# Six output offsets: from matrix products to broadcast loads with a centring on VectorE and GpSimd, with new instruction orders

## The chip, the cores and the metric

The kernel runs on 8 cores of one Trainium2 chip. Each core works on one sequence of 512 tokens with 128 channels; the weights are the same for all cores, and the cores don't talk to each other. The metric is the device time of the slowest core in microseconds (us), median of the runs. The program is one launch, with five engines on each core (TensorE, VectorE, ScalarE, GpSimd and SyncE; in the rows PE with its weight loads PEld, DVE, ACT, POOL and SP) that run their own instruction streams in order and wait for each other by semaphores.

## The reference

Four blocks follow each other, each added to the stream after a normalisation over the channels (mean off, divided by the standard deviation, no weights of its own):

```python
x = x + norm(linear_attention_stack(norm(x)))   # 6 layers
x = x + norm(spiking_mlp(norm(x)))
x = x + norm(state_space(norm(x)))              # by FFT of length 1024
x = x + norm(gated_shift_mlp(norm(x)))
```

A layer of the first block, which the change touches:

```python
xn = layernorm(x, ln1_w, ln1_b)
q, k, v = xn @ wq, xn @ wk, xn @ wv             # 8 heads of 16 channels
q = softmax over the 16 channels of a head;  k = softmax over the 512 tokens
context = k.T @ v  per head;   attn = q @ context
x = attn @ wo + bo + x
h = leaky(layernorm(x, ln2_w, ln2_b) @ w1);     x = h @ w2 + x
```

The output offset `bo` of a layer (128 numbers) is what the change computes in another way. In the third block the spectrum of the input is multiplied by the spectrum of a kernel: real part re*KRE - im*KIM, imaginary part re*KIM + im*KRB.

## The kernel before, in words

The sequence lies channels first, as 128 partitions by 512 tokens, in two halves of 256 tokens. An item i of the orders stands for layer i // 2, half i % 2; there are 12 of them. The stream XS is kept with its mean over the channels taken off: whatever is added to it (`wo`, `w2`, `bo`) is centred ahead of time, so that a layer norm needs the mean square alone (a product with MEAN, then Ln and Exp on ScalarE).

One layer goes over the engines like this, for each half: ScalarE squares XS (`square1`), TensorE sums (`variance1`), ScalarE makes the reciprocal root RS by Ln and Exp (`root1`), VectorE makes XN (`normal1`, L994) and, from the product `keys`, the scaled keys with their maximum (`keys_scale`, L982), GpSimd applies weight and offset of the norm (`affine`, XA, L640), TensorE makes queries and values, VectorE takes maximum, difference, sum and reciprocal of a head (`queries_max`, `queries_shift`, `queries_sum`, L1005 to L1016), ScalarE the exponentials and copies out of PSUM, GpSimd scales the queries (`queries_scale`, QN, L646), TensorE turns them (`queries_turn`). The context of both halves is masked (`masked`, L1020), multiplied with `wo` (`merge`) and scaled and offset on VectorE: MM = PSUM * GAIN + BM[l] (`merged`, L1030). Since the softmax of the queries sums to one in each of the 8 heads, the offset is carried as BM[l] = centred bo / 8 in every row of that matrix. `attend` multiplies the queries with MM, `residual1` (L1035) adds to XS, then come `variance2`, `root2`, the four `hidden` products, `scaled` (L1042), `leaky`, the four `second` products and `residual2` (L1047).

Beside this chain run: the folding of norm weights into weights on GpSimd (`fold_attention` for the keys, L603; `fold_first`, L607); the centring of `wo` and `w2` (`row_sums` on VectorE, L974; `centre` on GpSimd, L613 and L614); the hidden offsets (`hidden_bias_product` on TensorE, `bias_copy` on ScalarE); the exponents, powers and products of the third block's kernel (`exponents`, `coefficients`, `kernel_slices`, `kernel_copy`, `kernel_place`).

The six offsets come by a path of their own. `bo` lands on one partition (a DMA issued by ScalarE, L700). `offsets_turn` (L316) makes six columns of it by products with a contraction of one, `offsets_copy` copies them with a factor 1/8 (BOT), `output_bias(l)` (L322) multiplies the column, repeated to 128, with the centring matrix CENT, and `output_bias_copy(l)` (a ScalarE activation) copies the result to BM[l]. The semaphore bm_out counts these copies; `merged` waits for it, and so do the users of the PSUM bank pPREP.

In the third block `products(g)` (L1143 to L1146) and `spectra(g)` (L1151, L1153) run on VectorE for g = 0 and 1; the sum of the imaginary part for g = 0 is GpSimd's (`imaginary`, L668). TensorE's `inverse(2)`, `inverse(0)` wait for the first, `inverse(3)`, `inverse(1)` for the second; `back_even` and `back_odd` (L1159 to L1174) put the parts together, and `project_out` follows.

The order of each engine's instructions is written out by hand at the end of its block, as a long list of calls. `warm(n)` in TensorE's list are n products of zeros into a bank that nobody reads. SyncE issues all loads in one list: the input, layer 0 in two parts, the state parameters, layers 1 to 5, then the weights of the later blocks.

Of the kernel before, what the change touches and what calls it, by code (L numbers as in the profile page):

```python
# [9 lines left out]
ALU = mybir.AluOpType  # L10
# [92 lines left out]
def build(nc, x, layers, bo, dp, bins_, early, ssm, tail, out):  # L103
    ctx = ExitStack()
    with ctx:
# [6 lines left out]
        BO = sb("BO", LAYERS * P, rows=1)  # L112
# [27 lines left out]
        WSUM, BOT = sb("WSUM", 1 + FB), sb("BOT", LAYERS)  # L140
# [78 lines left out]
        def kernel_target(a, m):  # L219
# [3 lines left out]
            "bo_in early_in ssm_in late_in zero_set ones_set x_var x_ln x_rs x_cen xln_T xs_ready xc_T xc_ready "  # L223
            "k_f w1_f cb_ps bias_out wo_sum wo_c bo_T bo_c bm_ps bm_out "
# [5 lines left out]
            "t_sq t_var t_lv t_rs x1 fh_ps f_relu fh fy_ps ym spk cnt_ps x2 u_ps u_sum bands f_ps pr spectra imaginary inv_ps "  # L230
# [3 lines left out]
        s["x_in"] = [ctx.enter_context(nc.semaphore(f"x_in{h}")) for h in range(HALVES)]  # L234
        s["attn_in"] = ctx.enter_context(nc.semaphore("attn_in"))
# [14 lines left out]
        def _(sp):  # L250
# [16 lines left out]
        def _(pe):  # L267
# [30 lines left out]
            def input_centred_turn(h):  # L298
                pe.wait_ge(s["x_cen"], h + 1)
                if h == 0:  # L300
                    pe.wait_ge(s["bm_out"], 2)
                transposes(half(pPREP, h), half(XCT, h)).then_inc(s["xc_T"], 1)


            def hidden_bias_product(l, f):
                if f == 0:
                    weights_in(l)
                    if l == 0:
                        pe.wait_ge(s["bo_c"], 1)
                    if l:  # L310
                        pe.wait_ge(s["bm_out"], l)
                    if l == 2:
                        pe.wait_ge(s["xc_ready"], HALVES)
                mm(pPREP[:, f:f + 1], LAYER[l][:, W1 + f * P:W1 + (f + 1) * P], LAYER[l][:, LN + 3:LN + 4]).then_inc(s["cb_ps"], 1)

            def offsets_turn():  # L316
                pe.wait_ge(s["bo_in"], 16)
                for l in range(LAYERS):
                    last = mm(pPREP[:, l:l + 1], BO[0:1, l * P:(l + 1) * P], ONE[0:1, :])
                last.then_inc(s["bo_T"], 1)  # L320

            def output_bias(l):  # L322
                pe.wait_ge(s["bias_out"], l + 1)
                pe.wait_ge(s["bo_c"], 1)
                mm(pPREP[:, P:2 * P], BOT[:, l:l + 1].broadcast_to([P, P]), CENT).then_inc(s["bm_ps"], 1)

# [206 lines left out]

            start(); warm(1); warm(1); warm(1); input_turn(0); warm(1); warm(1); input_turn(1); warm(1); warm(1)
            warm(1); variance1(0); keys(0); variance1(1); keys(1); offsets_turn(); warm(1); queries(0); values(0)
            queries(1); values(1); weights_turn(0); weights_turn(1); hidden_bias_product(0, 0)
            hidden_bias_product(0, 1); hidden_bias_product(0, 2); hidden_bias_product(0, 3); context(0); context(1)
            output_bias(0); queries_turn(0); warm(1); merge(0); hidden_bias_product(1, 0); hidden_bias_product(1, 1)
            queries_turn(1); attend(0); hidden_bias_product(1, 2); hidden_bias_product(1, 3); attend(1); hidden(0, 0)
            hidden(0, 1); hidden(1, 0); variance2(0); variance2(1); hidden(1, 2); hidden(0, 2); hidden(0, 3)  # L540
            hidden(1, 1); hidden(1, 3); second(0, 0); second(0, 1); second(0, 2); second(0, 3); second(1, 0)
            second(1, 1); second(1, 2); second(1, 3); output_bias(1); variance1(2); keys(2); variance1(3); keys(3)
            input_centred_turn(0); input_centred_turn(1); warm(1); warm(1); warm(1); warm(1); queries(2); values(2)
            weights_turn(2); queries(3); values(3); weights_turn(3); hidden_bias_product(2, 0); context(2)
            hidden_bias_product(2, 1); context(3); hidden_bias_product(2, 2); hidden_bias_product(2, 3)
            queries_turn(2); merge(1); queries_turn(3); output_bias(2); attend(2); attend(3); warm(1); hidden(2, 0)
            hidden(2, 2); variance2(2); variance2(3); hidden(2, 1); hidden(2, 3); hidden(3, 0); hidden(3, 2)
            hidden(3, 1); hidden(3, 3); second(2, 0); second(2, 1); second(2, 2); second(2, 3); second(3, 0)
            second(3, 1); second(3, 2); second(3, 3); variance1(4); keys(4); keys(5); variance1(5)
            hidden_bias_product(3, 0); hidden_bias_product(3, 1); hidden_bias_product(3, 2); hidden_bias_product(3, 3)  # L550
            warm(1); warm(2); queries(4); values(4); values(5); queries(5); weights_turn(4); weights_turn(5)
            kernel_slices(0); context(4); context(5); kernel_slices(1); queries_turn(4); merge(2); output_bias(3)
            queries_turn(5); attend(4); attend(5); hidden(4, 0); hidden(4, 1); variance2(4); hidden(4, 2)
            hidden(4, 3); variance2(5); hidden(5, 2); hidden(5, 0); hidden(5, 1); hidden(5, 3); second(4, 0)
            second(4, 1); second(4, 2); second(4, 3); second(5, 0); second(5, 1); second(5, 2); second(5, 3)
            variance1(6); keys(6); variance1(7); keys(7); kernel_slices(2); kernel_slices(3); queries(6); values(6)
            weights_turn(6); queries(7); values(7); weights_turn(7); hidden_bias_product(4, 0)
            hidden_bias_product(4, 1); context(6); context(7); hidden_bias_product(4, 2); hidden_bias_product(4, 3)
            queries_turn(6); merge(3); output_bias(4); queries_turn(7); attend(6); attend(7); hidden(6, 0)
            hidden(6, 2); hidden(6, 1); variance2(6); variance2(7); hidden(7, 2); hidden(6, 3); hidden(7, 0)  # L560
            hidden(7, 1); hidden(7, 3); second(6, 0); second(6, 1); second(6, 2); second(6, 3); second(7, 0)
            second(7, 1); second(7, 2); second(7, 3); hidden_bias_product(5, 0); variance1(8); keys(8); variance1(9)
            keys(9); kernel_slices(4); kernel_slices(5); queries(8); values(8); weights_turn(8); queries(9)
            weights_turn(9); values(9); hidden_bias_product(5, 1); context(8); hidden_bias_product(5, 2); context(9)
            hidden_bias_product(5, 3); queries_turn(8); merge(4); output_bias(5); queries_turn(9); attend(8)
            attend(9); hidden(8, 0); hidden(8, 2); variance2(8); variance2(9); hidden(8, 1); hidden(8, 3)
# [781 lines left out]
```

## Time and profile before

| | |
|---|---|
| runs | 167.17 and 167.24 us, median 167.21 |
| profiled execution | 167.15 us, span of the slowest core (core 7) 165.0 us, so 2.15 us lie around the span |
| spans of the 8 cores | 164.3 to 165.0 us |
| granted TensorE clock | 1.000 on seven cores, 0.998 on core 7 |
| busy, core 7 | TensorE 155.3 us (94%), ScalarE 106.3, VectorE 101.5, GpSimd 43.0 |
| the chain that ended last | TensorE 62%, "issue" 22%, VectorE 9%, ScalarE 3%, GpSimd 2% |

The span runs from the first to the last instruction. Busy time of TensorE counts the products of zeros as well, and ends of matmuls are modelled, so 94% does not mean that it has no room. The span falls into the load and the first norm (to about 9 us), six layers of some 18 us each (to 119.6 us), the spiking block (to about 134 us), the spectra and the third block (to about 153 us) and the last block.

### The profile page before, as it was taken

Reading aid. Unit: us, or ns where it says so; the run is one execution under the profiler, and the core shown is the slowest. Engines: PE = TensorE matmul, PEld = TensorE weight load, DVE = VectorE, ACT = ScalarE, POOL = GpSimd, SP = SyncE. Lnnn points to the kernel's source line nnn. Section 1 sums busy time; section 2 is a strip of 40 time slices with the busy share of each in tenths; the row PEclk is TensorE's granted clock in tenths of the full one; section 3 lists DMA queues with packets and bytes.
Section 4 is the critical chain, followed back from the end, with each engine's and each line's share of the span. In section 5 each row is a group of like instructions: output and inputs, shape, how many; then the busy total and the mean of one; then the engine's idle time right before and its main releaser. Section 6 shows DMA issues by size and latency. Waiting matters only on the chain.

```text
span 165.0 us, 2930 instructions; the slowest of 8 cores (164.3 to 165.0 us)
## 1 busy us (share of the span) xinstructions
PE 155.3 (94%) x959; PEld 124.9 (76%) x959; DVE 101.5 (62%) x336; ACT 106.3 (64%) x306; POOL 43.0 (26%) x77
## 2 busy tenths in 40 slices
PE   7999999999999999999999999989999998879991
PEld 2479888897888787878888687858788787755670
DVE  0658566673647563773757474966848566878263
ACT  3377489969957487757866597739769571023681
POOL 1015992375916142330014211320000000600000
PEclk9999999999999999999999999999999999999999
DMA  4899999600000000000000000000000000000002
GB/s 142 178 298 315 336 358 335 147 1 4 0 0 2 4 0 0 2 0 4 2 0 0 4 0 0 0 0 4 2 0 2 0 4 0 0 0 0 4 0 64
DMA packets 2691, 9.12 MB, mean 55 GB/s; under 512 B 242, under 2 KB 1651, under 8 KB 2548
## 3 DMA queue, kind: packets, MB, share of 16 engines
q1 hardware_dynamic: 2530, 8.67, 17.7%
q10 hardware_dynamic: 146, 0.27, 0.5%
q8 instruction: 8, 0.13, 0.3%
q14 instruction: 7, 0.06, 0.1%
HBM read 8.67 MB, written 0.26 MB: 54 GB/s over the span
## 4 chain that ended last, share of the span: by engine, by line
PE 62%; issue 22%; DVE 9%; ACT 3%; POOL 2%; DVEq 0%; POOLq 0%
PE PS L269 58%; PE PS L273 4%; POOL QN L646 1%; DVE IST L1179 1%; ACT E L691 1%; DVE XS L1035 1%; DVE QD L1010 1%; DVE QMX L1005 1%; DVE MM L1030 1%; POOL E L668 1%; DVE XS L1047 1%; ACT LV L691 1%; ACT RS L691 1%; ACT SQ L691 1%; DVE QSM L1015 0%
## 5 line engine op out<-in xcount | busy, mean ns | idle before, releaser
L269 PE MATMUL PS<-XS,W1F 128*128 128x256 f32 x96 | 23.4, 383 | 0.7 <-DVE XS L1035 0.7
L269 PE MATMUL PS<-HL,LAYER 128*128 128x256 f32 x96 | 22.0, 379 | 0.0
L269 PEld LDWEIGHTS PS<-XS,W1F 128*128 128x128 f32 x96 | 17.7, 190 | 5.0 <-issue 2.6
L269 PEld LDWEIGHTS PS<-HL,LAYER 128*128 128x128 f32 x96 | 18.2, 190 | 2.6
L269 PE MATMUL PS<-ZERO 128*128 128x512 bf16 x57 | 17.1, 441 | 1.2 <-DVE ZERO L946 1.2
L269 PE MATMUL PS<-SQ,MEAN 128*128 128x256 f32 x60 | 17.6, 389 | 0.2
L691 ACT ACTIVATE SQ<-XS 128x256 f32<-128x256 f32 x26 | 10.6, 413 | 8.5 <-DVE XS L1047 4.9
L691 ACT ACTIVATE LV<-PS,EPSC 128x256 f32<-128x256 f32 x28 | 13.2, 470 | 4.5 <-PE PS L269 4.4
L640 POOL TENSOR_SCALAR XA<-XN,LAYER 128x256 f32<-128x256 f32 x12 | 6.6, 553 | 35.1 <-DVE XN L994 35.1
L269 PE MATMUL PS<-LAYER,XA 128*128 128x128 f32 x96 | 13.5, 284 | 0.0
L691 ACT ACTIVATE RS<-LV 128x256 f32<-128x256 f32 x30 | 12.5, 417 | 1.0
L269 PEld LDWEIGHTS PS<-SQ,MEAN 128*128 128x128 f32 x60 | 10.6, 190 | 3.3 <-ACT SQ L691 2.0
L269 PEld LDWEIGHTS PS<-LAYER,XA 128*128 128x128 f32 x96 | 11.9, 191 | 1.5 <-POOL XA L640 1.2
L269 PEld LDWEIGHTS PS<-ZERO 128*128 128x128 bf16 x57 | 6.2, 112 | 8.2 <-issue 3.9
L1042 DVE TENSOR_TENSOR QD<-PS,RS 128x256 f32<-128x256 f32 x12 | 5.1, 422 | 9.9 <-ACT RS L691 9.6
L1047 DVE TENSOR_TENSOR XS<-PS,XS 128x256 f32<-128x256 f32 x12 | 5.1, 424 | 7.6 <-PE PS L269 7.4
L646 POOL TENSOR_TENSOR QN<-QE,QRC 128x256 f32<-128x256 f32 x12 | 7.4, 620 | 8.4 <-DVE QRC L1016 8.2
L668 POOL TENSOR_TENSOR E<-E 128x256 f32<-128x256 f32 x1 | 1.0, 964 | 32.6 <-DVE E L1146 32.6
L994 DVE TENSOR_TENSOR XN<-XS,RS 128x256 f32<-128x256 f32 x12 | 5.2, 436 | 6.7 <-ACT RS L691 6.6
L691 ACT ACTIVATE EK<-KN,NM 128x256 f32<-128x256 f32 x12 | 6.0, 500 | 3.9 <-DVE NM L989 3.9
L694 ACT ACTIVATE QS<-PS 128x256 f32<-128x256 f32 x12 | 4.6, 384 | 5.7 <-PE PS L273 5.7
L614 POOL TENSOR_TENSOR LAYER<-LAYER,WSUM 128x640 f32<-128x640 f32 x6 | 7.5, 1255 | 0.5
(198 smaller groups left out, 341.6 us busy)
## 6 DMA issues: line engine op xcount, KB each, us to landing
LAYER<-in_layers SPq DMA_DIRECT2D x5, 770.0 KB, 13.4
LATE<-in_tail SPq DMA_DIRECT2D x1, 3137.5 KB, 25.0
LAYER<-in_layers SPq DMA_DIRECT2D x1, 576.0 KB, 7.4
XIN<-in_x SPq DMA_DIRECT2D x2, 128.0 KB, 3.5
CONST<-in_early ACTq DMA_DIRECT2D x1, 256.0 KB, 3.4
out<-QE SPq DMA_DIRECT2D x2, 128.0 KB, 1.9
LAYER<-in_layers SPq DMA_DIRECT2D x1, 194.0 KB, 3.8
STATE<-in_ssm SPq DMA_DIRECT2D x1, 128.0 KB
```

The costliest lines, as they stand in the source:

```text
L269: return nc.tensor.matmul(o, l, r, start=start, stop=stop, skip_group_check=True)
L273: last = nc.tensor.transpose(tile(o, j), tile(i, j), ID)
L614: tt(tiles(weights), tiles(weights), WSUM[:, 0:blocks].unsqueeze(2).broadcast_to([P, blocks, P]), ALU.subtract).then_inc(s["wo_c"], 1)
L640: ts(half(XA, h), half(XN, h), LAYER[l][:, LN:LN + 1], LAYER[l][:, LN + 1:LN + 2], ALU.mult, ALU.add).then_inc(s["xa"], 1)
L646: tt(heads(half(QN, h)), heads(half(QE, h)), QRC[:, a].unsqueeze(2).broadcast_to([P, TILES * HEADS // 2, DH]), ALU.mult).then_inc(s["q_nrm ...
L668: tt(im, im, blocks(PR, g), ALU.add).then_inc(s["imaginary"], 1)
L691: return nc.scalar.activation(o, i, f, **k)
L694: return nc.scalar.activation(o, i, ACT.Copy)
L994: tt(half(XN, h), half(XS, h), half(RS[0], h), ALU.mult).then_inc(s["xn"], 1)
L1005: nc.vector.tensor_reduce(QMX[:, head_columns(h)], heads(left(C[h])), AX.X, ALU.max).then_inc(s["q_max"], 1)
L1042: tt(half(HB[f], h), hidden_part(h, f), half(RS[1], h), ALU.mult).then_inc(s["hb"], 1)
L1047: tt(half(XS, h), left(A[h]), half(XS, h), ALU.add).then_inc(s["resid2"], 1)
```

## The change

The offsets no longer go over TensorE and ScalarE. Two DMAs on SyncE's queue load `bo` to all 128 partitions: layer 0's row of 128 numbers (64 KB in all) ahead of layer 1's weights, the five other rows (320 KB) behind them. VectorE sums each row (`offset_sums`, one reduction for layer 0, one for the rest), GpSimd divides by 128 (`offset_means`) and writes BM[l] = (bo - mean) / 8 (`output_bias`, one instruction for each layer). The products, copies and waits of the old path go; what waited for bm_out to use the bank pPREP now waits for bias_out. The sum for the imaginary part at g = 0 moves from GpSimd to VectorE. All five engines' lists get a new order. The helpers:

```diff
-        BO = sb("BO", LAYERS * P, rows=1)
+        BO = sb("BO", LAYERS * P)
...
-        WSUM, BOT = sb("WSUM", 1 + FB), sb("BOT", LAYERS)
+        WSUM, BOSUM = sb("WSUM", 1 + FB), sb("BOSUM", LAYERS)
...
             sp.dma_start(DP[:, :], dp).then_inc(s["ssm_in"], 16)
+            sp.dma_start(BO[:, 0:P], bo[:, 0:P].broadcast_to([P, P])).then_inc(s["bo_in"][0], 16)
             for l in range(1, LAYERS):
                 sp.dma_start(LAYER[l][:, :], layers[l]).then_inc(s["w_in"][l], 16)
+                if l == 1:
+                    sp.dma_start(BO[:, P:], bo[:, P:].broadcast_to([P, (LAYERS - 1) * P])).then_inc(s["bo_in"][1], 16)
...
-            def offsets_turn():
-                pe.wait_ge(s["bo_in"], 16)
-                for l in range(LAYERS):
-                    last = mm(pPREP[:, l:l + 1], BO[0:1, l * P:(l + 1) * P], ONE[0:1, :])
-                last.then_inc(s["bo_T"], 1)
-
-            def output_bias(l):
-                pe.wait_ge(s["bias_out"], l + 1)
-                pe.wait_ge(s["bo_c"], 1)
-                mm(pPREP[:, P:2 * P], BOT[:, l:l + 1].broadcast_to([P, P]), CENT).then_inc(s["bm_ps"], 1)
...
             def inverse(blk):
                 pe.wait_ge(s["spectra"], blk % 2 + 1)
-                if blk % 2 == 0:
-                    pe.wait_ge(s["imaginary"], 1)
...
+            def offset_means(part):
+                pool.wait_ge(s["bo_sum"], part + 1)
+                first, end = ((0, 1), (1, LAYERS))[part]
+                part_done(ts(BOSUM[:, first:end], BOSUM[:, first:end], 1.0 / P, 0.0, ALU.mult, ALU.add))
+
+            def output_bias(l):
+                ts(BM[l][:, :], BO[:, l * P:(l + 1) * P], BOSUM[:, l:l + 1], 1.0 / HEADS, ALU.subtract, ALU.mult).then_inc(s["bm_out"], 1)
...
-            def imaginary(g):
-                pool.wait_ge(s["pr"], g + 1)
-                im = blocks(YF[:, SEQ:2 * SEQ], g)
-                tt(im, im, blocks(PR, g), ALU.add).then_inc(s["imaginary"], 1)
...
-                act.dma_start(BO[:, :], bo).then_inc(s["bo_in"], 16)
...
-            def offsets_copy():
-                act.wait_ge(s["bo_T"], 1)
-                activation(BOT[:, :], pPREP[:, 0:LAYERS], ACT.Copy, scale=1.0 / HEADS).then_inc(s["bo_c"], 1)
-
-            def output_bias_copy(l):
-                act.wait_ge(s["bm_ps"], l + 1)
-                copy(BM[l][:, :], pPREP[:, P:2 * P]).then_inc(s["bm_out"], 1)
...
+            def offset_sums(part):
+                dve.wait_ge(s["bo_in"][part], 16)
+                first, end = ((0, 1), (1, LAYERS))[part]
+                nc.vector.tensor_reduce(BOSUM[:, first:end], tiles(BO[:, first * P:end * P]), AX.X, ALU.add).then_inc(s["bo_sum"], 1)
...
-                last = tt(re, re, blocks(PI, g), ALU.subtract)
-                if g:
-                    last = tt(im, im, blocks(PR, g), ALU.add)
-                last.then_inc(s["spectra"], 1)
+                tt(re, re, blocks(PI, g), ALU.subtract)
+                tt(im, im, blocks(PR, g), ALU.add).then_inc(s["spectra"], 1)
```

The first three layers of the lists (GpSimd's whole) and the parts of the last blocks that differ, new order only; [] marks what stands where in the old one:

```
TensorE, layer 0
variance1(0) variance1(1) keys(0) keys(1) hidden_bias_product(0, 0..3) queries(0) values(0) weights_turn(0) queries(1) weights_turn(1) values(1)
warm warm context(0) context(1) hidden_bias_product(1, 0..1) queries_turn(0) merge(0) hidden_bias_product(1, 2..3) queries_turn(1) attend(0) attend(1) hidden(0, 0) ...
[old: variance1(0) keys(0) variance1(1) keys(1) offsets_turn warm queries(0) values(0) queries(1) values(1) weights_turn(0) weights_turn(1)
 hidden_bias_product(0, 0..3) context(0) context(1) output_bias(0) queries_turn(0) warm merge(0) hidden_bias_product(1, 0..1) queries_turn(1)
 attend(0) hidden_bias_product(1, 2..3) attend(1) hidden(0, 0) ...]
TensorE, layer 2
hidden_bias_product(3, 0) warm x3 kernel_slices(0) queries(4) values(4) queries(5) weights_turn(4) values(5) weights_turn(5) kernel_slices(1)
context(4) context(5) queries_turn(4) hidden_bias_product(3, 1..2) merge(2) queries_turn(5) attend(4) attend(5) hidden_bias_product(3, 3) hidden(4, 0) ...
[old: hidden_bias_product(3, 0..3) warm x3 queries(4) values(4) values(5) queries(5) weights_turn(4) weights_turn(5) kernel_slices(0)
 context(4) context(5) kernel_slices(1) queries_turn(4) merge(2) output_bias(3) queries_turn(5) attend(4) attend(5) hidden(4, 0) ...]
TensorE, third block
spectrum(5) spectrum(6) stream_turn(0) stream_turn(1) spectrum(7) spectrum(8) transform(0) transform(1) inverse(2) inverse(0) inverse(3) inverse(1)
warm(6) offset_product(1) offset_product(0) project_out(0) project_out(1) warm x18
[old: stream_turn(0) stream_turn(1) behind transform(1); no warm between inverse(1) and offset_product(1)]
VectorE, layer 0
normal1(0) keys_scale(0) keys_scale(1) normal1(1) offset_sums(0) queries_max(0) queries_shift(0) queries_max(1) gains(0) queries_shift(1)
queries_sum(0) queries_sum(1) masked(0) row_sums(1, 0) merged(0) offset_sums(1) residual1(0) residual1(1) decay() scaled(0, 0) ...
[old: normal1(0) keys_scale(0) normal1(1) keys_scale(1) decay() queries_max(0) ... masked(0) merged(0) residual1(0) residual1(1) row_sums(1, 0..1) ...]
GpSimd
constants fold_attention(0) fold_first(0) affine(0) affine(1) offset_means(0) joint_sum(0) output_bias(0) centre(0) queries_scale(0..1)
fold_first(1) fold_attention(1) centre(1) exponents(0..2) offset_means(1) affine(2..3) output_bias(1) joint_sum(1) queries_scale(2..3)
exponents(3) coefficients(0..1) fold_attention(2) output_bias(2..4) fold_first(2..3) centre(2) affine(4..5) joint_sum(2) queries_scale(4..5)
fold_first(4) fold_attention(3) affine(6..7) fold_first(5) joint_sum(3) centre(3) queries_scale(6..7) fold_attention(4) affine(8..9)
fold_attention(5) joint_sum(4) centre(4) queries_scale(8..9) output_bias(5) centre(5) affine(10..11) joint_sum(5) queries_scale(10..11)
mixed_weights centre(6)
[old: coefficients(0..1) fold_attention(2..5) affine(4..5) joint_sum(2) centre(2) queries_scale(4..5) centre(3) centre(4) affine(6..7) joint_sum(3) queries_scale(6..7) ...]
ScalarE, layer 0
root1(0) root1(1) keys_exp(0) keys_exp(1) values_copy(0) queries_exp(0) weights_copy(0) weights_copy(1) values_copy(1) queries_exp(1) bias_copy(0) ...
[old: root1(1) offsets_copy() decay() keys_exp(0) keys_exp(1) values_copy(0) queries_exp(0) values_copy(1) weights_copy(0) weights_copy(1) queries_exp(1)
 bias_copy(0) output_bias_copy(0) ...]
```

## Rows read from the trace of the kernel before

**Rows 1.** The page of the profile: the chain that ended last, shares by engine.

```profile
PE 62%; issue 22%; DVE 9%; ACT 3%; POOL 2%; DVEq 0%; POOLq 0%
```

**Rows 2.** Timeline (start us, us, engine, line, operation, [idle before]), VectorE, layers 0 to 2.

```profile
27.90 0.42 DVE L1047 TENSOR_TENSOR XS<-PS,XS 128x256 f32<-128x256 f32 x1 [0.52 <-PE PS L269]
...
36.22 0.35 DVE L1030 SCALAR_TENSOR_TENSOR MM<-PS,GAIN,BM 128x128 f32<-128x128 f32 x1 [0.75 <-PE PS L269]
...
45.98 0.42 DVE L1047 TENSOR_TENSOR XS<-PS,XS 128x256 f32<-128x256 f32 x1 [1.30 <-PE PS L269]
...
54.71 0.35 DVE L1030 SCALAR_TENSOR_TENSOR MM<-PS,GAIN,BM 128x128 f32<-128x128 f32 x1 [0.93 <-PE PS L269]
```

**Rows 3.** Timeline, layer 0, and one row of layer 1 for comparison.

```profile
9.67 0.88 DVE L974 TENSOR_REDUCE WSUM<-LAYER 128x2 f32<-128x256 f32 x2 [2.61 <-DMA LAYER<-in_layers]
...
11.17 1.50 PE L269 MATMUL PS<-ONE,BO 1*128 1x1 f32 x12
...
11.35 0.42 ACT L691 ACTIVATE RS<-LV 128x256 f32<-128x256 f32 x1
...
18.11 0.35 DVE L1030 SCALAR_TENSOR_TENSOR MM<-PS,GAIN,BM 128x128 f32<-128x128 f32 x1 [0.69 <-PE PS L269]
...
19.26 0.42 DVE L1035 TENSOR_TENSOR XS<-PS,XS 128x256 f32<-128x256 f32 x1 [0.79 <-PE PS L269]
...
30.07 0.42 ACT L691 ACTIVATE RS<-LV 128x256 f32<-128x256 f32 x1
```

**Rows 4.** Instructions grouped by line and shape (xcount | busy us, mean ns), whole span.

```profile
L614 POOL TENSOR_TENSOR LAYER<-LAYER,WSUM 128x640 f32<-128x640 f32 x6 | 7.5, 1255 | 0.5
...
L607 POOL TENSOR_SCALAR W1F<-LAYER 128x512 f32<-128x512 f32 x6 | 4.1, 688 | 0.0
...
L974 DVE TENSOR_REDUCE WSUM<-LAYER 128x3 f32<-128x384 f32 x6 | 3.3, 545 | 0.0
...
L603 POOL TENSOR_SCALAR KF<-LAYER 128x128 f32<-128x128 f32 x6 | 2.1, 365 | 4.4 <-DMA LAYER<-in_layers 4.4
...
L613 POOL TENSOR_SCALAR WSUM<-WSUM 128x5 f32<-128x5 f32 x6 | 1.2, 200 | 8.9 <-DVE WSUM L974 8.9
```

**Rows 5.** Windows: stretch and its length, busy us of each engine, clock, DMA share, GB/s.

```profile
0.70:7.20 6.50, 6.01 (x15) 2.10 (x16) 2.77 (x13) 2.59 (x6) 0.85 (x7) 1.00 0.67 159
7.20:12.60 5.40, 5.40 (x34) 4.11 (x33) 2.45 (x7) 3.21 (x8) 0.60 (x2) 1.00 0.99 297
```

**Rows 6.** Timeline of GpSimd, layers 2 and 3.

```profile
44.03 1.40 POOL L603 TENSOR_SCALAR KF<-LAYER 128x128 f32<-128x128 f32 x4
48.30 0.55 POOL L640 TENSOR_SCALAR XA<-XN,LAYER 128x256 f32<-128x256 f32 x1 [2.87 <-DVE XN L994]
...
68.38 0.56 POOL L640 TENSOR_SCALAR XA<-XN,LAYER 128x256 f32<-128x256 f32 x1 [1.03 <-DVE XN L994]
...
71.32 1.27 POOL L646 TENSOR_TENSOR QN<-QE,QRC 128x256 f32<-128x256 f32 x2 [2.05 <-DVE QRC L1016]
```

**Rows 7.** Timeline of the third block.

```profile
141.33 0.42 DVE L1151 TENSOR_TENSOR E<-E 128x256 f32<-128x256 f32 x1
...
141.38 0.96 POOL L668 TENSOR_TENSOR E<-E 128x256 f32<-128x256 f32 x1 [32.62 <-DVE E L1146]
...
141.68 0.41 DVE L1143 TENSOR_TENSOR E<-PS,KRE 128x256 f32<-128x256 f32 x1
...
142.49 3.69 PE L269 MATMUL PS<-LATE,E 128*128 128x256 f32 x16 [0.42 <-POOL E L668]
...
143.12 0.54 DVE L1151 TENSOR_TENSOR E<-E 128x256 f32<-128x256 f32 x1
...
146.01 1.03 PE L269 MATMUL PS<-CONST,LATE 128*128 128x256 f32 x4
...
148.08 1.16 PE L269 MATMUL PS<-LATE,E 128*128 128x128 f32 x8 [1.04 <-DVE E L1172]
...
149.07 4.05 PE L269 MATMUL PS<-ZERO 128*128 128x512 bf16 x18
```

More of the change, by code:

```diff
@@ L532, in gated_centre @@
                 last.then_inc(s["gc_ps"], 1)
[L534 to L553, printed above, removed]
@@ L554, in _ @@
-            hidden(4, 3); variance2(5); hidden(5, 2); hidden(5, 0); hidden(5, 1); hidden(5, 3); second(4, 0)
+            start(); warm(1); warm(1); warm(1); input_turn(0); input_turn(1); warm(1); warm(1); warm(1); variance1(0)
+            variance1(1); keys(0); keys(1); hidden_bias_product(0, 0); hidden_bias_product(0, 1)
+            hidden_bias_product(0, 2); hidden_bias_product(0, 3); queries(0); values(0); weights_turn(0); queries(1)
+            weights_turn(1); values(1); warm(1); warm(1); context(0); context(1); hidden_bias_product(1, 0)
@@ new lines, in _ @@
+            second(2, 3); second(3, 0); second(3, 1); second(3, 2); second(3, 3); variance1(4); keys(4); keys(5)
+            variance1(5); hidden_bias_product(3, 0); warm(1); warm(2); kernel_slices(0); queries(4); values(4)
+            queries(5); weights_turn(4); values(5); weights_turn(5); kernel_slices(1); context(4); context(5)
+            queries_turn(4); hidden_bias_product(3, 1); hidden_bias_product(3, 2); merge(2); queries_turn(5)
+            attend(4); attend(5); hidden_bias_product(3, 3); hidden(4, 0); hidden(4, 2); variance2(4); variance2(5)
@@ L564, in _ @@
-            weights_turn(9); values(9); hidden_bias_product(5, 1); context(8); hidden_bias_product(5, 2); context(9)
-            hidden_bias_product(5, 3); queries_turn(8); merge(4); output_bias(5); queries_turn(9); attend(8)
-            attend(9); hidden(8, 0); hidden(8, 2); variance2(8); variance2(9); hidden(8, 1); hidden(8, 3)
-            hidden(9, 0); hidden(9, 2); hidden(9, 1); second(8, 0); second(8, 1); hidden(9, 3); second(8, 2)
-            second(8, 3); second(9, 0); second(9, 1); second(9, 2); second(9, 3); keys(10); variance1(10)
@@ L584, in _ @@
[L584 to L585 removed]
+            weights_turn(6); queries(7); values(7); weights_turn(7); hidden_bias_product(4, 0); context(6)
+            hidden_bias_product(4, 1); context(7); hidden_bias_product(4, 2); hidden_bias_product(4, 3)
+            queries_turn(6); merge(3); hidden_bias_product(5, 0); hidden_bias_product(5, 1); queries_turn(7)
@@ new lines, in _ @@
+            queries_turn(9); hidden_bias_product(5, 3); attend(8); attend(9); hidden(8, 0); hidden(9, 0); variance2(8)
+            hidden(8, 1); variance2(9); hidden(8, 2); hidden(8, 3); hidden(9, 2); hidden(9, 1); hidden(9, 3)
+            second(8, 0); second(8, 1); second(8, 2); second(8, 3); second(9, 0); second(9, 1); second(9, 2)
+            second(9, 3); variance1(10); keys(10); variance1(11); keys(11); kernel_slices(6); kernel_slices(7)
+            queries(10); values(10); weights_turn(10); queries(11); weights_turn(11); values(11); context(10)
```

207 lines of the change are left out of this document (106 added, 101 removed).

## The prediction

> **What bounds the kernel now.** I read the page first, for the chain that ended last: TensorE holds 62% of it, VectorE 9%, GpSimd 2% [rows 1]. TensorE's share is its in-order stream, in which each layer has two kinds of stretch. From MM to the end of the layer TensorE runs attend, hidden, variance and second products back to back. In front of MM a dependent chain over all five engines sets the pace, and TensorE's place in it is partly filled with products of zeros. So I read next, in the timeline, when the stream XS is ready (end of the second `residual2`) and when MM starts. Layer 0 ends at 27.90 + 0.42 = 28.32, layer 1 at 46.40; MM of layer 1 starts at 36.22, that of layer 2 at 54.71 [rows 2]. From XS to MM, layer 1 needs 7.90 us and layer 2 needs 8.31. From MM to the next XS layer 1 needs 46.40 - 36.22 = 10.18, and the change takes nothing out of that stretch. What can be gained lies in front of MM, in layers 0 and 2, and in the third block. Layers 1, 3, 4 and 5 keep their order in front of MM but for work that stands in gaps.
>
> **The old offset path in layer 0.** The six products of `offsets_turn` hold TensorE from 11.17 for 1.50 us [rows 3] and push the first queries back; in front of MM VectorE makes XN of the second half ahead of the keys' maximum. Layer 0 needs from the end of its second RS (11.35 + 0.42 = 11.77) to MM 18.11 - 11.77 = 6.34 us. Layer 1, whose order has no such products and takes the maximum first, needs from 30.07 + 0.42 = 30.49 to 36.22, that is 5.73 [rows 2, 3]. The change gives layer 0 the order of layer 1. I take the difference, 0.6 us. Bounds: nothing, if another link holds layer 0 (it has GpSimd's centring in front of the scaling of the queries, which layer 1 lacks), and 0.95 by stepping through the new lists with the durations of the old timeline, which puts MM at about 17.15. In the other layers `output_bias` and its copy stand beside the chain: between `merge` and `attend` TensorE waits for MM in any case. I give them nothing.
>
> **The new path.** VectorE gets two reductions. The nearest row is 0.545 us for three blocks of 128 columns [rows 4]; by blocks, five are 0.91, and one lies between 0 and 0.545; I take 0.28 for it. The one for layer 0 stands ahead of `queries_max`, where VectorE waits for the queries anyway. The other stands between MM and `residual1(0)`, where VectorE is idle for 0.79 [rows 3]: 0 to 0.12 late, I take 0.05. If the cover were gone, both together would cost 1.2 us.
>
> GpSimd gets two small divisions (0.20 each) and six centrings in the form of the key folding (128x128, one pointer scalar, two operations: 0.365) [rows 4]. Where they stand decides. In layer 2 GpSimd is free of its long kernel products at 44.03 [rows 6]. Now a folding (0.35), three centrings (3 x 0.35), two foldings of the hidden weights (2 x 0.69) and `centre(2)` (0.20 + 1.26, and 0.5 / 6 = 0.08 idle between) come before `affine(4)`: 0.35 + 1.05 + 1.38 + 1.54 = 4.32, so it is free at 48.35, and XA started at 48.30 in the old trace [rows 4, 6]. Queued behind are `affine(4)`, with it queries(4) and all of layer 2. I take 0.05; if each centring took the 0.55 of XA, it would be 0.65. In layer 3 `fold_first(5)`, the sum of the keys and `centre(3)` now stand between XA and the scaling of the queries: 68.38 + 0.56 + 0.69 + 0.20 + 1.54 = 71.37, against 71.32 [rows 4, 6]: 0.05 again. In layer 0 two foldings moved ahead wait for their weights in slack; centring and `centre(0)` end before the query sums in my stepping.
>
> On this the row shows one thing more: the same VectorE subtraction takes 0.42 us at 141.33 and 0.54 at 143.12, when GpSimd is at work on the mixed weights [rows 7]. The Trainium skill (GPSIMD Engine Reference, section 8, Key points) says that GpSimd shares its SBUF interfaces with VectorE and contends with VectorE instructions that have two SBUF inputs. By this rule, XN of layer 2, which will lie beside `centre(2)`, would be 0.12 later as an estimate; the trace agrees in size.
>
> DMA. The two loads go on SyncE's queue behind layer 0 and cost it two issues; the queue is never late for its users. 159 GB/s for 6.50 us is 1.03 MB by 7.20, then 297 GB/s [rows 5]. Input (256 KB), constants (256) and layer 0 (770) are 1.31 MB, so read by 8.15; with 1.5 us more until VectorE's wait for layer 0 ended (9.67, [rows 3]) the offset row of layer 0, 192 KB later with the state parameters, lands at about 10.3. `offset_sums(0)` is due at 12.6 by the stepping. Layer 1's weights come at about 13, first wanted at 15.7; everything behind shifts by 384 KB, 1.3 us, with far more slack. So nothing, and up to a few us if the load lands out of this order.
>
> **Layer 2.** The new list starts `queries(5)` ahead of `values(5)`, moves the first eight kernel products into the wait for XA, and hidden offsets behind the merge. The chain is then like layer 1's: 8.31 - 7.90 = 0.41 [rows 2]. I take 0.4, between 0 and 0.6.
>
> **Third block.** GpSimd's sum of 0.96 us (141.38 to 142.34, products from 142.49) leaves the path [rows 7]. In its place VectorE adds one sum of 0.35 (141.33 to the next start 141.68). `inverse(2)` can start at about 142.15, 0.34 earlier. But what ends last is then VectorE's second half: `products(1)` begins 0.35 later, its difference starts at 143.12 + 0.35 = 143.47 and its sum at 143.82, and that ends at 144.24, so `inverse(3)` starts at 144.29. In the old trace it starts after eight of the inverse's sixteen passes; these take (146.01 - 142.49) / 16 = 0.22 each, so at 144.25. The inverse ends 0.05 later, not earlier. Then six products of zeros now stand ahead of the offset products. They take 4.05 / 18 = 0.22 each, 1.3 in all; with the offset products' four passes (0.88) TensorE is free at 146.01 + 0.05 + 2.18 = 148.24, where `project_out` started at 148.08 on VectorE's word [rows 7]. So the block is 0.15 longer. Bounds: 0.3 shorter, if VectorE's second half keeps its old time, and 0.3 longer. The last block's new order leaves `gate(1)` fourth on TensorE, and the final exponentials where they were: nothing.
>
> **Sum.** -0.6 (layer 0) + 0.05 (second reduction) - 0.4 (layer 2) + 0.1 (GpSimd, layers 2 and 3) + 0.15 (third block) = -0.7 us. The profiled execution took 167.15 (2.15 around its span), the median of the runs is 167.21; so 166.45 by the execution and 166.5 by the median. I take the lower of the two, rounded down, 166.4, since the stepping through layer 0 gave more than the comparison of layers.
>
> **Rivals.**
> (a) More gain: layer 0 gives its 0.95, layer 2 its 0.6, the third block 0.2. For it: the stepping, and the waits of TensorE in front of MM. Against: GpSimd's list has no slack at two places. 167.2 - 1.75 = 165.5. Chance 0.17.
> (b) No gain: GpSimd's centrings and foldings take XA's 0.55 rather than 0.365, so `affine(4)` waits 0.65, layer 2 gains nothing, and the third block takes its 0.3 while layer 0 gives 0.3 to 0.6. For it: the places with 0.05 to spare [rows 6]; against: the same instruction form ran four times in 1.40. 166.9 to 167.4. Chance 0.22.
> (c) Slower: the offset row's load lands late. `offset_sums(0)` waits for it with `queries_max(0)` and everything of VectorE's list behind it, so each us is a us of the total. The deciding point is a landing at about 13.3, where the gain of 0.7 is used up. If it lands with layer 1's weights or a little behind, at 14 to 15, the time is 167.9 to 168.9; with layer 3's, at about 18.3 (3.87 MB up to there: 7.20 + 2.84 / 0.297 + 1.5), about 172.2. For it: the DMA engines are busy 0.99 from 7.20 on [rows 5] and 128 rows of 512 bytes are small pieces. Against: its place in the queue. Chance 0.07.
> (d) The old path was hidden all along (what replaces it is as long): within 0.2 of 167.2. I count it with (b).
>
> **How the numbers follow.** Forecast (165.9 to 166.9) 0.54, (a) 0.17, (b) with (d) 0.22, (c) 0.07. The range reaches down over (a) to 165.3 and up over (b) to 167.5; (c) and the outermost of (a) are left out. A change of 2% (3.3 us) is about what a measurement of this kernel can tell from none. Faster by more would need twice the bound of (a): 0.03. Slower by more is the far end of (c): 0.03. Within 2%: 0.94.
>
> **What would show it.** Right: MM of layer 0 near 17.5, XS to MM of layer 2 near 7.9, `inverse(3)` waiting for VectorE's last sum with TensorE idle ahead of it, `project_out` waiting for nothing, no wait of VectorE for `in_bo`. Wrong: a VectorE wait for that DMA; XA of layer 2 later than 0.2 after XN; layer 0 unchanged in length.

## The result, and the profile after

The changed kernel takes 169.69 us (median, 169.2 to 170.52) against 167.31 of the kernel before beside it: ratio 1.0126, 95% interval 1.0096 to 1.0157. It is slower by 1.3%, where 0.5% faster was forecast. The profiled execution took 169.58 us, with a span of 167.8 us on core 1 (before: 165.0). Some executions of every kernel fall into a slower state, in which the cores of one die show a lower granted clock; all ratios (of means) and medians here and below leave them out.

First the timeline of VectorE, rows that answer to [rows 2] and [rows 3]:

```profile
17.40 0.35 DVE L1013 SCALAR_TENSOR_TENSOR MM<-PS,GAIN,BM 128x128 f32<-128x128 f32 x1 [0.67 <-PE PS L273]
17.67 0.81 DVE L959 TENSOR_REDUCE BOSUM<-BO 128x5 f32<-128x640 f32 x1
...
27.16 0.42 DVE L1030 TENSOR_TENSOR XS<-PS,XS 128x256 f32<-128x256 f32 x1 [1.30 <-PE PS L273]
35.49 0.35 DVE L1013 SCALAR_TENSOR_TENSOR MM<-PS,GAIN,BM 128x128 f32<-128x128 f32 x1 [0.35 <-PE PS L273]
...
45.26 0.42 DVE L1030 TENSOR_TENSOR XS<-PS,XS 128x256 f32<-128x256 f32 x1 [1.30 <-PE PS L273]
46.97 0.43 DVE L977 TENSOR_TENSOR XN<-XS,RS 128x256 f32<-128x256 f32 x1 [1.29 <-ACT RS L681]
...
47.94 1.14 DVE L977 TENSOR_TENSOR XN<-XS,RS 128x256 f32<-128x256 f32 x1 [0.20 <-ACT RS L681]
...
54.78 0.35 DVE L1013 SCALAR_TENSOR_TENSOR MM<-PS,GAIN,BM 128x128 f32<-128x128 f32 x1 [0.63 <-PE PS L273]
```

MM of layer 0 starts at 17.40 instead of 18.11. That is not yet a gain of layer 0, as the forecast counted it from the end of the second RS:

```profile
10.12 0.88 DVE L952 TENSOR_REDUCE WSUM<-LAYER 128x2 f32<-128x256 f32 x2 [2.92 <-DMA LAYER<-in_layers]
...
10.61 0.42 ACT L681 ACTIVATE RS<-LV 128x256 f32<-128x256 f32 x1
...
13.73 0.72 POOL L609 TENSOR_SCALAR BM<-BO,BOSUM 128x128 f32<-128x128 f32 x1
...
14.71 1.25 POOL L600 TENSOR_TENSOR LAYER<-LAYER,WSUM 128x640 f32<-128x640 f32 x1
15.93 1.20 POOL L640 TENSOR_TENSOR QN<-QE,QRC 128x256 f32<-128x256 f32 x2
```

That RS ends at 11.03 here and at 11.77 in [rows 3], so MM is early because the first norm was. From RS to MM this core needs 6.37 us, where it was 6.34: VectorE waited for layer 0's weights until 10.12, and its first XN came 0.7 us after the first RS. On the four of the 8 cores where these weights hold nothing up, it is 5.96 to 5.98, a gain of 0.4. On all of them GpSimd goes from the centred offset (BM) over `centre(0)` to the scaling of the queries (QN) without a pause.

Layer 1 needs from XS to MM 35.49 - 27.58 = 7.91, as before. Layer 2 loses: 54.78 - 45.68 = 9.10, where before it was 8.31 and 7.9 was forecast. The second XN of that layer takes 1.14 us instead of 0.46. GpSimd's timeline, which answers to [rows 6], and the group of its new instruction show why:

```profile
43.27 0.40 POOL L589 TENSOR_SCALAR KF<-LAYER 128x128 f32<-128x128 f32 x1
43.61 2.13 POOL L609 TENSOR_SCALAR BM<-BO,BOSUM 128x128 f32<-128x128 f32 x3
45.69 1.39 POOL L593 TENSOR_SCALAR W1F<-LAYER 128x512 f32<-128x512 f32 x2
47.02 0.44 POOL L599 TENSOR_SCALAR WSUM<-WSUM 128x5 f32<-128x5 f32 x1
47.54 1.25 POOL L600 TENSOR_TENSOR LAYER<-LAYER,WSUM 128x640 f32<-128x640 f32 x1
48.79 1.25 POOL L634 TENSOR_SCALAR XA<-XN,LAYER 128x256 f32<-128x256 f32 x2
```
```profile
L609 POOL TENSOR_SCALAR BM<-BO,BOSUM 128x128 f32<-128x128 f32 x6 | 4.3, 730 | 0.0
```

A centred offset takes 0.73 us, not 0.365. `centre(2)` (47.54) therefore starts after XN, and the affines (XA) behind it at 48.79: 0.49 later than before, in a timeline that is 0.7 earlier.

Still, all this is 0.4 us at the end: the stores are issued at 162.35 instead of 161.95. The rest lies behind them, where the prediction had costed nothing. SyncE's list and waits:

```profile
162.35 1.11 SPq L267 DMA_DIRECT2D out<-QE  x2
```
```profile
SPq L105 <- DMA out<-QE: 3.9, 1, 3.9
```

Before, the last of these waits lasted 1.6 us. From the first store's issue to the end of the span it is 5.45 us instead of 3.05, and around the span it is 1.8 instead of 2.15; with the 0.4 that makes the 2.4 us between the two profiled executions. The DMA queues (packets, MB, share of 16 engines) say what is different; the stretches are 163 to 164, 164 to 165 and 166 to 167 us of the changed kernel:

```profile
q1 hardware_dynamic: 284, 0.14, 44.7%
...
q1 hardware_dynamic: 252, 0.12, 40.0%
q14 instruction: 1, 0.01, 15.2%
...
q1 hardware_dynamic: 8, 0.00, 1.2%
```

The output is 544 packets. 536 of them have gone by 165, and then 8 more come after 166. Between them stands one packet of instructions (8 KB). It takes 15.2% of 16 engines' microsecond, 2.4 us. Packet by packet, the first of the 8 late ones ends 0.02 us after the packet of instructions, on each of the 8 cores. In the kernel before, all 544 were through at 164.2, and the same kind of packet came at 166.6, after the span:

```profile
q14 instruction: 1, 0.01, 3.2%
```

That is 0.5 us; such packets take 0.3 to 0.6 us elsewhere in these two traces. So I had two losses to explain: layer 2, and the end.

### The profile page after: what moved, and what is told of

Read it like the earlier page. It is cut to its first block, busy times and chain, and to the rows that moved or that the text cites. A ratio compares the mean times of both kernels' runs of the same rounds, so it can differ in the third digit from the quotient of the medians.

```text
span 167.8 us, 2879 instructions; the slowest of 8 cores (166.8 to 167.8 us)
## 1 busy us (share of the span) xinstructions
PE 153.7 (92%) x935; PEld 121.7 (73%) x935; DVE 103.9 (62%) x339; ACT 105.8 (63%) x299; POOL 46.1 (27%) x84
## 4 chain that ended last, share of the span: by engine, by line
PE 58%; DVE 14%; POOL 10%; ACT 6%; DMA 5%; issue 3%; SPq 1%; DVEq 0%; POOLq 0%
PE PS L273 54%; DMA LAYER<-in_layers 5%; PE PS L277 4%; POOL E L622 3%; POOL LAYER L600 2%; POOL BM L609 2%; ACT E L681 2%; ACT SQ L681 1%; POOL QN L640 1%; DVE XS L1030 1%; DVE IST L1160 1%; POOL W1F L593 1%; POOL XA L634 1%; DVE WSUM L952 1%; DVE MM L1013 1%
## 5 line engine op out<-in xcount | busy, mean ns | idle before, releaser
L273 PE MATMUL PS<-ZERO 128*128 128x512 bf16 x57 | 16.5, 430 | 1.2 <-DVE ZERO L924 1.2
L273 PE MATMUL PS<-LAYER,XA 128*128 128x128 f32 x96 | 14.3, 286 | 1.7 <-POOL XA L634 1.7
L977 DVE TENSOR_TENSOR XN<-XS,RS 128x256 f32<-128x256 f32 x12 | 5.8, 479 | 4.4 <-ACT RS L681 4.4
L273 PE MATMUL PS<-ET,VS 128*128 128x128 f32 x48 | 7.6, 288 | 0.1
```

Source lines behind the costliest of these rows:

```text
L273: return nc.tensor.matmul(o, l, r, start=start, stop=stop, skip_group_check=True)
L977: tt(half(XN, h), half(XS, h), half(RS[0], h), ALU.mult).then_inc(s["xn"], 1)
```

## The experiments

Ratios are to the kernel before, run on the same chip beside each run, where it took 167.06 to 167.12 us. By its ratio the changed kernel would take 169.2 there (168.7 to 169.7 by the interval). That is an estimate, as it was not run there itself; the first two edits of it below, which mend nothing, took 168.9, so I give what an edit takes off as counted from 168.9 and from 169.2.

**What draws the instruction packet, or is it something else?** Three candidates: SyncE's list (two loads longer), VectorE's list (three instructions longer), or the products of zeros that are gone from the end of TensorE's list, after which the granted clock falls to its lower level of 1.2 GHz ahead of the landing.

Two loads more on SyncE, before:

```diff
+ sp.dma_start(SPARE[:, 0:P], bo[:, 0:P].broadcast_to([P, P])).then_inc(s["stored"], 16)
...
+ sp.dma_start(SPARE[:, P:], bo[:, P:].broadcast_to([P, (LAYERS - 1) * P])).then_inc(s["stored"], 16)
```

> The kernel before, with two loads more on SyncE's list at the places of the changed kernel's (64 KB and 320 KB of output offsets into a tile that nothing reads; SyncE's last wait counts them). Theory F (the last 8 KB instruction packet falls among the output's packets because SyncE's list is two instructions longer): the packet stands near 164 us instead of 166, takes over 1.5 us, the last output packets land some 2 us later, and the time is 169.0 to 169.8. Theory V (it is VectorE's list, longer by three, that draws the packet): the packet stays at 166, 167.2 to 167.6. Theory C (the products of zeros that are gone from the end, and with them the granted clock, set the landing): 167.2 to 167.6, as TensorE's list is untouched.

Measured: 167.12 us, ratio 1.0013 (0.9988 to 1.0039), last packet behind the span. SyncE's list does not draw it, and the loads' own 384 KB cost nothing. One of the ten executions, the profiled one, took 169.16, but not by the packet: its core 6 is some 3 us behind the others from the first norm on (span 167.0, the others 163.7 to 165.0), and on all 8 cores the packet comes 1.6 us after the span.

Three instructions more on VectorE, before:

```diff
  nc.vector.memset(ZERO[:, :], 0.0).then_inc(s["zero_set"], 1)
+ for n in range(3):
+     nc.vector.memset(SPARE[:, n:n + 1], 0.0)
```

> The kernel before, with three memsets of 128x1 more at the head of VectorE's list, where it waits for the input. Theory F (SyncE's list): 167.2 to 167.6, last instruction packet at 166. Theory V (VectorE's list, three longer in the changed kernel): packet near 164, 169.0 to 169.8. Theory C: 167.2 to 167.6.

Measured: 168.42 us, ratio 1.0074 (1.0053 to 1.0096). Its DMA rows for 162 to 163, 163 to 164, 164 to 165 and 165 to 166 us:

```profile
q1 hardware_dynamic: 159, 0.08, 26.1%
...
q1 hardware_dynamic: 377, 0.18, 58.1%
q14 instruction: 1, 0.01, 10.3%
...
q1 hardware_dynamic: 1, 0.00, 0.1%
...
q1 hardware_dynamic: 7, 0.00, 1.1%
```

Three 128x1 memsets, in a place where VectorE only waits for the input, make the kernel 1.2 us slower: the packet is among the stores, and on this core the last 7 or 8 output packets come over a microsecond behind the others. Less than the 169.0 that I expected: the packet took 10.3% (1.65 us) here, not 2.4, and 0.3 to 1.75 on the other cores.

The products of zeros back at the end of the changed kernel:

```diff
- value(0); value(1); gated_centre(0); gated_centre(1); warm(1)
+ value(0); value(1); warm(1); warm(1); gated_centre(0); gated_centre(1); warm(4); warm(1)
```

> The changed kernel, with the products of zeros at the end as before (two ahead of the last centring, five behind it, against one). Theory C (granted clock at the end): the clock stays at the upper level to 164 and the time falls to 167.2 to 167.8. Theories F and V: the last instruction packet stays at 164 and the time at 169.4 to 169.9.

Measured: 168.85 us, ratio 1.0112 (1.0090 to 1.0133), no change that can be told. The windows (length, busy us of PE, PEld, DVE, ACT and POOL, granted clock, DMA share, GB/s) of the changed kernel and of this one:

```profile
164.00:165.00 1.00, 0.00 (x0) 0.00 (x0) 0.00 (x0) 0.00 (x0) 0.00 (x0) 0.50 0.55 130
```
```profile
164.00:165.00 1.00, 0.00 (x0) 0.00 (x0) 0.00 (x0) 0.00 (x0) 0.00 (x0) 1.00 0.50 136
```

The clock is restored (1.00 instead of 0.50) and the output moves no faster. The clock is a bystander here.

SyncE's list of the changed kernel brought back to its old length, two small loads going to ScalarE's start and ahead of its `square1(2)`:

```diff
- sp.dma_start(DP[:, :], dp).then_inc(s["ssm_in"], 16)
- sp.dma_start(BIN[:, :], bins_.broadcast_to([P, P])).then_inc(s["late_in"], 16)
...
+ act.dma_start(DP[:, :], dp).then_inc(s["ssm_in"], 16)
...
+ act.dma_start(BIN[:, :], bins_.broadcast_to([P, P])).then_inc(s["late_in"], 16)
```

> The changed kernel, with two of SyncE's small loads (the skip weights' row, 0.5 KB, and the bins, 64 KB) issued by ScalarE instead: SyncE's list is as long as before, ScalarE's two longer. Theory F: the last instruction packet moves behind the stores (166 or later), output issue to landing is 1.9 us again, and the time is 167.2 to 167.8. Theories V and C: 169.4 to 169.9.

Measured: 168.86 us, ratio 1.0107 (1.0086 to 1.0127), the packet still among the stores. Nothing comes back. My first favourite, SyncE, is out from both sides.

**Moving the packet.** If its place in VectorE's list decides, 24 instructions more must draw it ahead of the stores and take the loss away. The same loop with 24 memsets, in the changed kernel:

> The changed kernel, with 24 memsets of 128x1 at the head of VectorE's list, where it waits for the input. Theory V (the last 8 KB instruction packet is drawn by a place in VectorE's list): 24 instructions more draw it 24 instructions sooner, ahead of the stores (155 to 161 us); no output packet stands behind it, output issue to landing is 1.9 us again, and the time is that of before plus the 0.4 us by which the stores are issued later: 167.2 to 167.9. Rival (any longer list of VectorE makes the end slower): 169 or more.

Measured: 167.41 us, ratio 1.0019 (1.0009 to 1.0029): 1.5 to 1.8 us off for a list that is 24 instructions longer. The packet stands between 151 and 153 us, with no other transfer around it, and SyncE's last wait is 1.4 us:

```profile
q14 instruction: 1, 0.01, 1.6%
```
```profile
SPq L105 <- DMA out<-QE: 1.4, 1, 1.4
```

The packet came earlier than the 155 to 161 that I gave. The same loop in the kernel before:

> The kernel before, with 24 memsets of 128x1 at the head of VectorE's list. Theory V: the last instruction packet stands ahead of the stores (155 to 161 us) and costs nothing, 167.0 to 167.4, although three memsets cost 1.2 us. Rival (each instruction more on VectorE adds at the end): 169 or more.

Measured: 166.61 us, ratio 0.9968 (0.9955 to 0.9980). Faster than both theories had it, and 0.45 us under the kernel before, although the packet of the latter came behind the span and the spans (164.3 to 164.9) are as before. One memset alone:

> The kernel before, with a single 128x1 memset more at the head of VectorE's list. Three drew the instruction packet among the stores, none did not. Theory V allows either: with the packet near 163 to 164 the time is 168.0 to 168.6, with the packet at 166 it is 167.0 to 167.3. A time between would speak against it.

Measured: 166.59 us, ratio 0.9975 (0.9965 to 0.9985), the packet between 165 and 166 us, 1.1 us after the span instead of 1.6. So one instruction is not enough to bring the packet among the stores and three are. I was also wrong that a packet behind the span is free wherever it stands: at 1.6 us behind it, 2.15 us of device time lie around the span; at 1.1 us behind it or long before it, as in these two runs, 1.8. What it holds up there can't be seen, as the trace ends.

The traces also show the place in the list. Counted with its waits, VectorE has 441 records in the trace of the kernel before, and 444 in the changed kernel and in the kernel with three memsets. In these two and in the four other runs with 444 records, the packet starts when 443 of them have started, on all 8 cores, and the first late output packet ends 0.02 us after it.

**Layer 2.** The centred offsets in another form of the same sum:

```diff
- part_done(ts(BOSUM[:, first:end], BOSUM[:, first:end], 1.0 / P, 0.0, ALU.mult, ALU.add))
+ part_done(ts(BOSUM[:, first:end], BOSUM[:, first:end], -1.0 / (P * HEADS), 0.0, ALU.mult, ALU.add))
...
- ts(BM[l][:, :], BO[:, l * P:(l + 1) * P], BOSUM[:, l:l + 1], 1.0 / HEADS, ALU.subtract, ALU.mult)
+ ts(BM[l][:, :], BO[:, l * P:(l + 1) * P], 1.0 / HEADS, BOSUM[:, l:l + 1], ALU.mult, ALU.add)
```

> The changed kernel, with the centred offsets formed by GpSimd as offsets times 1/8 plus a mean that is already divided by -8, instead of offsets minus mean, times 1/8. Theory P (the form costs the time): about 0.37 us each instead of 0.73, layer 2's first residual sum to its last residual sum 8.0 us instead of 9.1, and 1.0 us off the time of the changed kernel, 167.9 to 168.6, with the instruction packet still among the stores. Rival (the time is GpSimd's beside VectorE, whatever the form): 0.7 us each and 168.8 to 169.6.

Measured: 167.90 us, ratio 1.0046 (1.0031 to 1.0061), so 1.0 to 1.3 us off. With the 24 memsets as well:

> Both edits: the longer VectorE list and the other form of the centring. Theories V and P: 166.1 to 166.9, under the kernel before by 0.3 to 1.0 us; it is then what the prediction's sum (0.7 us gained) describes. If the two losses share a cause: 167.2 or more.

Measured: 166.27 us, ratio 0.9950 (0.9934 to 0.9966). The group of the centred offsets and GpSimd's and VectorE's rows of layer 2:

```profile
L610 POOL TENSOR_SCALAR BM<-BO,BOSUM 128x128 f32<-128x128 f32 x6 | 2.2, 370 | 0.0
```
```profile
46.16 1.26 POOL L601 TENSOR_TENSOR LAYER<-LAYER,WSUM 128x640 f32<-128x640 f32 x1
...
46.83 0.87 DVE L980 TENSOR_TENSOR XN<-XS,RS 128x256 f32<-128x256 f32 x1 [1.29 <-ACT RS L682]
...
53.95 0.35 DVE L1016 SCALAR_TENSOR_TENSOR MM<-PS,GAIN,BM 128x128 f32<-128x128 f32 x1 [0.63 <-PE PS L274]
```

Against the run with the 24 memsets alone (167.41) that is 1.1 us off, against the other form alone (167.90) 1.6. The centred offsets take 0.37 us each, the price of the prediction. In the timelines the form gives back 0.7 us in layer 2 (9.10 to 8.42) and 0.2 in layer 0, where RS to MM is now 5.74 instead of 5.96 on the cores that do not wait for weights. Yet XS to MM of layer 2 is 53.95 - 45.53 = 8.42, not 7.9: XN still lies beside `centre(2)` and takes 0.87. So next `centre(2)` goes back to where the kernel before has it:

```diff
- centre(2); affine(4); affine(5); joint_sum(2); queries_scale(4)
+ affine(4); affine(5); joint_sum(2); centre(2); queries_scale(4)
```

> As the run with both edits (longer VectorE list, other form of the centring), and GpSimd's centring of layer 2's output weights goes back behind that layer's affines and joint sum, where it stands in the kernel before. Theory S (that subtraction beside VectorE's normalization is what doubles the latter, 0.87 instead of 0.42 us, and holds layer 2): the normalizations of layer 2 take 0.42 to 0.45 us, layer 2's first residual sums to its last 7.9 to 8.0 us from their ends instead of 8.4, and the time is 165.7 to 166.0. Rival (the normalization is late for another reason): 166.2 to 166.5.

Measured: 165.99 us, ratio 0.9941 (0.9925 to 0.9957), the fastest of all, and under both kernels. Against the run before, 0.3 us by the medians; the intervals overlap, so the timeline decides:

```profile
46.74 0.42 DVE L980 TENSOR_TENSOR XN<-XS,RS 128x256 f32<-128x256 f32 x1 [1.29 <-ACT RS L682]
47.70 0.46 DVE L980 TENSOR_TENSOR XN<-XS,RS 128x256 f32<-128x256 f32 x1 [0.20 <-ACT RS L682]
53.54 0.35 DVE L1016 SCALAR_TENSOR_TENSOR MM<-PS,GAIN,BM 128x128 f32<-128x128 f32 x1 [0.88 <-PE PS L274]
```

XN is back at 0.42 and 0.46, and XS to MM is 53.54 - 45.44 = 8.10: 0.3 of the 0.5 that was left. What holds the other 0.2 I have not settled. Then this move alone in the changed kernel, with the slow form:

> The changed kernel with that one edit alone: the centring of layer 2's output weights behind the affines; the centred offsets stay in the form that takes 0.71 us. Theory P and S (the slow form costs only because the weights' centring stands between it and the affines): GpSimd is free at 47.1, before the first normalization ends, layer 2 takes 7.9 to 8.1 us instead of 9.1, and the time is 1.1 us under the changed kernel's, 167.9 to 168.4, with the instruction packet still among the stores. Rival (three slow centrings alone make the affines late): 8.5 us or more and 168.6 to 169.2.

Measured: 167.83 us, ratio 1.0053 (1.0039 to 1.0066), 1.1 to 1.4 us off. GpSimd:

```profile
43.37 2.17 POOL L609 TENSOR_SCALAR BM<-BO,BOSUM 128x128 f32<-128x128 f32 x3
45.45 1.42 POOL L593 TENSOR_SCALAR W1F<-LAYER 128x512 f32<-128x512 f32 x2
47.36 0.55 POOL L634 TENSOR_SCALAR XA<-XN,LAYER 128x256 f32<-128x256 f32 x1 [0.49 <-DVE XN L977]
```

The three centrings still take 2.17 us, but GpSimd then waits 0.49 us for XN, and XS to MM is 8.10 as with both edits. In layer 2 the slow form costs only with `centre(2)` queued between it and the affines. In layer 0 it still costs 0.2: RS to MM is 5.96 there.

**The products in the third block.**

```diff
- warm(6); offset_product(1); offset_product(0); project_out(0); project_out(1); warm(3)
+ offset_product(1); offset_product(0); project_out(0); project_out(1); warm(6); warm(3)
```

> As the run before last, and the six products of zeros of the third block go back behind the output projection. The prediction charged them 0.15 us: 0.1 to 0.2 us less, 165.5 to 165.9. Rival (VectorE's last imaginary sum sets the third block, so that the products stand in a wait): no difference.

Measured: 167.06 us, ratio 0.9999 (0.9986 to 1.0013), 1.1 us slower than without this edit, against every expectation. The project-out came 0.09 us sooner (6.02 instead of 6.11 us after the first inverse), but the six products now extend a series of 18. This run, and then the turn of the shift (L278) without the edit:

```profile
148.40 5.34 PE L274 MATMUL PS<-ZERO 128*128 128x512 bf16 x24
153.58 0.60 PE L278 MATMUL PS<-CONST,SQ 128*128 128x128 f32 x4
```
```profile
152.40 0.44 PE L278 MATMUL PS<-CONST,SQ 128*128 128x128 f32 x2 [0.17 <-DVE SQ L1187]
```

I had overlooked that the change had filled this series up to 18 again (3 + 1 + 7 + 1 + 1 + 1 + 4). With 18, TensorE still waits 0.17 us for VectorE in front of the turn; 24 at 0.22 us run past that wait, and the turn stands behind them. The edit tested two things at once.

## Why the prediction was wrong, and where it was right

**The step that failed first: the end.** The prediction gave "the last block's new order" nothing, and that was right up to the stores: 162.35 against 161.95, the 0.4 that the blocks ahead brought with them. Its sum then took what lies behind the stores as fixed: "2.15 around its span" in words, and the 3.05 us from issue to the span's end without a word. They became 1.8 and 5.45. It had no term for where the instruction packets fall. Three instructions more on VectorE (two reductions and the imaginary sum) brought one among the stores, and that cost 1.5 to 1.8 us (167.41 when it was moved away; 1.6 between the two runs with the other form). Without it the time lies at the upper end of rival (b). The cause is shown from both sides: the packet brought in by three idle memsets, and taken out by 24. That the late output packets end right behind it is read from the traces; that they wait on the one DMA engine that carries it is argued from their number, 544 / 16 = 34 to an engine, of which the last few are late; no view shows the engine. Why the packet itself takes 1.65 to 2.4 us there on the cores shown, and not 0.5, stays open. The Trainium skill (Runtime: NRT & Kernel Launch, "Instruction fetch mechanics") says that the sequencer fetches its next block by a DMA queue of its own while it runs, at a cost that is "mostly hidden". The trace agrees for the packets elsewhere, 0.3 to 0.6 us each beside work; this one, with only the last transfer to hide it, was not hidden.

**The step that failed second: GpSimd's centrings.** "Six centrings in the form of the key folding ... 0.365" took the price of mult, mult for subtract, mult. The instruction took 0.73, outside the upper bound of 0.55 too. In layer 2 the place was named right ("XA of layer 2 later than 0.2 after XN" was the sign of a wrong forecast), and rival (b) has the mechanism; the affines came 1.2 us late relative to the stream, not 0.05 or 0.65, and XS to MM is 1.2 over the forecast. In layer 0 the place was missed: "centring and `centre(0)` end before the query sums" failed, as `centre(0)` ends at 15.96 and the reciprocal of the first query sum at 15.62, and the slow form cost 0.2 of the 0.6.

The second part of the loss in layer 2 is contention, which the prediction named at 0.12 and left out of its sum. Measured were 0.45 (0.87 for 0.42) and 0.68 (1.14 for 0.46). The rule of the Trainium skill (GPSIMD Engine Reference, section 8, Key points), that GpSimd contends with VectorE instructions that have two SBUF inputs, holds here. Its size could not be read from my row of [rows 7], since GpSimd's instruction there was a short one:

```profile
143.02 0.36 POOL L661 TENSOR_SCALAR LAYER<-LATE 128x128 f32<-128x128 f32 x1
```

It ends at 143.38, and VectorE's subtraction, begun at 143.12, ends 0.28 later, at 143.66. XN ends 0.28 after `centre(2)` in the run with both edits (47.70 after 47.42) and 0.29 after it in the changed kernel (49.08 after 48.79), on all 8 cores within 0.02. So what VectorE lost in these rows follows what was left of the GpSimd instruction when its own began: 0.26 us in the old row, 0.59 and 0.85 beside `centre(2)`.

**Right.** Second reduction: 0.81 us long, inside the idle time of VectorE (from MM to the first residual sum 1.15 us in both). The loads: VectorE waits for neither, so rival (c) fell. Third block: relative to a stream 0.31 late (last residual sum 119.51 for 119.20), `inverse(2)` came 0.35 earlier, `inverse(3)` waited 0.53 us for VectorE, and project-out was 0.17 late for 0.15:

```profile
142.45 4.12 PE L273 MATMUL PS<-LATE,E 128*128 128x256 f32 x16 [0.52 <-DVE E L1135]
144.57 1.59 PEld L273 LDWEIGHTS PS<-LATE,E 128*128 128x128 f32 x8 [0.53 <-DVE E L1135]
146.40 1.46 PE L273 MATMUL PS<-ZERO 128*128 128x512 bf16 x6
148.56 0.62 PE L273 MATMUL PS<-LATE,E 128*128 128x128 f32 x4
```

**Right once the centrings are mended, and by luck before.** Layer 0: the 0.71 between the two MM is near the forecast 0.6, but the earlier first norm made it. From RS to MM the gain was 0.4 at best with the slow form, and is 0.6 with the other: 5.74, where the forecast's comparison with layer 1 gave 5.73.

**Small misses.** Layers 3 to 5 lose 0.2 us together (last XS of layer 2 to last XS of layer 5: 54.97 for 54.73), where I had 0.05: 0.08 each behind MM in layers 3 and 4 (10.26 for 10.18) and in front of MM in layer 5 (8.03 for 7.95), on all cores. What causes them is not settled. With both failures mended the stores are issued at 161.06, 0.75 ahead of the kernel before with 24 memsets (161.81), and the times differ by 0.6 (165.99, 166.61), near the 0.7 of the sum. That is in part luck: layer 2 gives 0.2 of its 0.4, layers 3 to 5 lose 0.2, and 0.2 of the 0.75 is again an earlier first norm (second RS until 11.44 for 11.64).

## What to carry to other kernels

Count the instructions that a change adds to each engine, and look up where the instruction packets fall: near the last store, two instructions (three memsets against one) decided 1% of the time here, and idle instructions at the head of a list move the packet. Price an instruction by a row of the same two operations, not of the same shape; and ask of each queued instruction whether it must stand ahead of the one on the chain, since that order decided in layer 2 whether a price of double cost 1 us or nothing. Count a gain from the event that starts the stretch, not from the start of the trace: the first norm of this kernel ends between 10.4 and 11.8 us, depending on the core.

## What the runs showed that I had not expected

- An 8 KB instruction packet takes 0.3 to 0.6 us elsewhere and 1.65 to 2.4 us among output packets in the rows shown; over the 8 cores of the changed kernel it is 1.8 to 2.4, with the three memsets 0.3 to 1.75.
- GpSimd's tensor-scalar instruction at 128x128 takes 0.73 us as subtract, mult and 0.37 as mult, add or mult, mult.
- VectorE's 128x256 subtraction or product of two SBUF inputs, 0.42 us alone, ended 0.28 or 0.29 us after the GpSimd instruction that it met in the rows shown, whether that was a tensor-scalar with 0.26 us left (0.54) or a 128x640 tensor-tensor with 0.85 left (1.14).
- With the last instruction packet 1.6 us behind the span, 2.15 us of device time lie around the span; with it 1.1 us behind, or ahead of the stores, 1.8: one idle memset made the kernel before 0.25% faster.
